# Attention probabilities turned on VectorE and exchanged through DRAM, instead of transposed on TensorE

### What is the reference?

```python
def attention(x, adj, Wq, bq, Wk, bk, Wv, bv):      # 8 heads of 64
    q, k, v = ((x @ W + b).reshape(b, n, H, HD) ...)
    scores = einsum('bihd,bjhd->bhij', q, k) / sqrt(HD)
    scores = scores + where(adj == 0, -1e9, 0)
    weights = softmax(scores, axis=-1)
    return einsum('bhij,bjhd->bihd', weights, v).reshape(b, n, H * HD)

h = maximum(layernorm(x), 0)
x = x + attention(h, adj, ...)
h = maximum(layernorm(x), 0)
x = x + norm_adj @ (h @ weight) + bias      # norm_adj: adj scaled by degrees
```

### What does the change do?

The exponential now writes back into its PSUM bank, and there are four score banks in place of two score and two transpose banks. VectorE transposes each 128x512 block of probabilities in 32x32 blocks into `blocks`. Each half head (two row blocks) is stored to DRAM and loaded again with the 32-row groups moved to other partitions, which completes the transpose, into `PTLO` (four buffers). ScalarE rounds the high part into `PTHI`, GpSimd subtracts in place to leave the low part, and TensorE weighs V by half heads, 256 columns at a time: half head k, which is row blocks 2k and 2k + 1 of the batch, in quarters 2k + 3 and 2k + 4. DMA issues, layer norm steps and GpSimd's additions move to other quarters, and `x` is loaded in four parts. The diff, cut:

```diff
-X1_STATS = ((1, 1), (1, 1), (1, 1), (1, 2))
-X1_APPLY = ((1, 3), (2, 0), (2, 0), (2, 1))
...
+X1_STATS = ((1, 3), (1, 3), (2, 0), (2, 0))
+X1_APPLY = ((2, 1), (2, 1), (2, 2), (2, 2))
...
+HALVES = 2 * HEADS
+def weighed(n):
+    return ((n - 3) // 2, (0, 1)) if n % 2 else (n // 2 - 2, (2, 3))
...
-        probs = sb("probs", [P, 2, TB, TOK])
-        PT = sb("PT", [P, TB, 2, TOK], F32R)
+        blocks = sb("blocks", [P, 2, 2 * DIM])
+        PTLO = sb("PTLO", [P, 4, 4, 2 * TB, 32], F32R)
+        PTHI = sb("PTHI", [P, 2, 2 * TB, 4, 32], F32R)
+        exchange = nc.dram_tensor("exchange", [4, 4, P, 2 * P], F32)
...
# SyncE
+            def store_blocks(b, k):
+                sp.wait_ge(turned, 2 * (HALVES * b + k + 1))
+                sp.dma_start(exchange[k % 4].rearrange("q (c b) e -> (q c) (b e)", b=4),
+                             blocks[:, k % 2]).then_inc(blocks_stored[k % 2], 16)
+            def load_blocks(b, k):
+                sp.wait_ge(blocks_stored[k % 2], 16 * (HALVES // 2 * b + k // 2 + 1))
+                sp.dma_start(PTLO[:, k % 4].bitcast(F32).rearrange("p q m r -> p q (m r)"),
+                             exchange[k % 4].rearrange("q p e -> p q e")).then_inc(blocks_loaded[k % 4], 16)
...
             def batch(b, first=False, last=False):
+                for n in range(HEADS * TB):
+                    if n % 2 == 0 and not (last and n // 2 + 1 >= HALVES):
+                        store_blocks(b, n // 2 + 1)
+                    if n % 2 == 1 and not (last and n // 2 + 1 >= HALVES):
+                        load_blocks(b, n // 2 + 1)
...
# TensorE
-                need(pe, exp_done, g - 1)
+                need(pe, turned, g - 3)
...
-            def turn(b, h, j):
...
-                for i in range(TB):
-                    mm = nc.tensor.transpose(turn_bank[j % 2][:, P * i:P * i + P],
-                                             probs[:, h % 2, i, P * j:P * j + P], ident[:])
...
-                for s in (HI, LO):
-                    mm = nc.tensor.matmul(o_bank[h % 2][:], VS[:, j, h].rearrange("p s d -> p (s d)"), PT[:, j, s],
-                                          start=(j == 0 and s == HI), stop=(j == TB - 1 and s == LO))
+                if n % 2:
+                    pe.wait_ge(pt_done, HALVES * b + k + 1)
+                for j in blocks_of_j:
+                    for s in (HI, LO):
+                        if s == HI:
+                            moving = PTHI[:, k % 2, 2 * j:2 * j + 2].rearrange("p i q r -> p (i q r)")
+                        else:
+                            moving = PTLO[:, k % 4, :, 2 * j:2 * j + 2].rearrange("p q i r -> p i q r")
+                        mm = nc.tensor.matmul(o_bank[h % 2][:, 256 * half:256 * half + 256],
+                                              VS[:, j, h % HEADS].rearrange("p s d -> p (s d)"), moving,
+                                              start=(j == 0 and s == HI), stop=(j == TB - 1 and s == LO))
...
# ScalarE
+                nc.scalar.activation(score_bank[i][:], score_bank[i][:], ACT.Exp, scale=-1.0,
...
+            def pt_hi_part(b, k):
+                act.wait_ge(blocks_loaded[k % 4], 16 * (HALVES // 4 * b + k // 4 + 1))
+                need(act, pv_done, HALVES * b + k - 1)
+                nc.scalar.copy(PTHI[:, k % 2].rearrange("p m q r -> p q m r"),
+                               PTLO[:, k % 4].bitcast(F32)).then_inc(pt_hi, 1)
...
# VectorE
-            def pt_lo_part(b, h, j):
-                dve.wait_ge(pt_hi, GB * b + TB * h + j + 1)
-                nc.vector.tensor_tensor(PT[:, j, LO], turn_bank[j % 2][:], PT[:, j, HI].bitcast(F32),
-                                        ALU.subtract).then_inc(pt_done, 1)
+            def turn(b, m):
+                k, i = m // 2, m % TB
+                if m % 2 == 0:
+                    need(dve, blocks_stored[k % 2], 16 * (HALVES // 2 * b + k // 2))
+                dve.wait_ge(exp_done, GB * b + m + 1)
+                to = blocks[:, k % 2].rearrange("p (b j i r) -> p b j i r", b=4, j=TB, i=2)
+                nc.vector.transpose(to[:, :, :, i % 2], score_bank[i][:].rearrange(
+                    "p (j c b) -> p b j c", j=TB, b=4)).then_inc(turned, 1)
...
+                        n = TB * h + q
+                        if not last or n + 3 < GB:
+                            turn(b, n + 3)
...
# GpSimd
+            def pt_lo_part(b, k):
+                pool.wait_ge(pt_hi, HALVES * b + k + 1)
+                nc.gpsimd.tensor_tensor(PTLO[:, k % 4], PTLO[:, k % 4].bitcast(F32),
+                                        PTHI[:, k % 2].rearrange("p m q r -> p q m r").bitcast(F32),
+                                        ALU.subtract).then_inc(pt_done, 1)
...
+                for n in range(HEADS * TB):
+                    if n % 2 == 1:
+                        pt_lo_part(b, n // 2)
```

More of the change, by code:

```diff
@@ L50 @@
          3, 3, 2, 3, 2, 3, 2, 3, 3, 3, 3, 3, 3, 3, 2, 2)
-X1_STATS = ((1, 1), (1, 1), (1, 1), (1, 2))
-X1_APPLY = ((1, 3), (2, 0), (2, 0), (2, 1))
-X1_HI = ((2, 0), (2, 1), (2, 1), (2, 2))
-X1_LO = ((2, 1), (2, 2), (2, 2), (2, 3))
-X_STATS = ((0, 0), (0, 0), (0, 0), (0, 3))
+X1_STATS = ((1, 3), (1, 3), (2, 0), (2, 0))
+X1_APPLY = ((2, 1), (2, 1), (2, 2), (2, 2))
+X1_HI = ((2, 2), (2, 2), (2, 3), (2, 3))
+X1_LO = ((2, 3), (2, 3), (3, 0), (3, 0))
+X_STATS = ((0, 3), (1, 1), (2, 0), (2, 1))
 X_APPLY = ((3, 1), (3, 2), (3, 3), (3, 3))
+X_LOAD = (0, 2, 4, 6)
 BEFORE = tuple(zip([("X", c, 0) for c in range(CB)] + [("K", 0, 0), ("Q", 0, 0)]
@@ L182, in gnn_layers @@
         turned, pt_hi, pt_done, pv_done = sem("turned"), sem("pt_hi"), sem("pt_done"), sem("pv_done")
+        blocks_stored = [sem(f"blocks_stored{s}") for s in range(2)]
+        blocks_loaded = [sem(f"blocks_loaded{s}") for s in range(4)]
         o_lower, o_done = sem("o_lower"), sem("o_done")
@@ L208, in _ @@
             for t in range(TB):
-                sp.dma_start(hn[:, t], x_rows[0, :, t]).then_inc(x0_loaded[t], 16)
-            sp.dma_start(probs[:, 0], wk.rearrange("(c p) n -> p c n", p=P)).then_inc(wk_loaded, 16)
-            sp.dma_start(probs[:, 1], wq.rearrange("(c p) n -> p c n", p=P)).then_inc(wq_loaded, 16)
+                sp.dma_start(hn[:, t], x_rows[0, :, t]).then_inc(x_loaded[t], 16)
+            wk_raw = blocks[:].rearrange("p s e -> p (s e)").rearrange("p (c n) -> p c n", c=CB)
+            sp.dma_start(wk_raw, wk.rearrange("(c p) n -> p c n", p=P)).then_inc(wk_loaded, 16)
+            sp.dma_start(res[:], wq.rearrange("(c p) n -> p c n", p=P)).then_inc(wq_loaded, 16)
             sp.dma_start(bk_cols[:], bk.rearrange("(c p) -> p c", p=P), allow_slow_non_contiguous=True).then_inc(cols_loaded, 16)
@@ L224, in double_k, with load_acc @@
                 sp.dma_start(KS[0:HD, p % 2, 1].bitcast(F32), KS[HD:P, p % 2, 1].bitcast(F32)).then_inc(k_doubled[p % 2], 16)
-            def load_acc(b):
-                for t in range(TB):
+            def load_acc(b, *rows):
+                for t in rows:
                     need(sp, h1_done, TB * (b - 1) + t + 1)
                     sp.dma_start(acc[:, t], x_rows[b, :, t]).then_inc(acc_loaded, 16)
[L232 to L235, removed]
@@ L237, in batch, with load_x @@
-            def batch(b, first=False, last=False):
[L238 to L251, removed]
+            def load_x(b, t):
+                if t == 0:
+                    sp.wait_ge(psum_ready["X"], CB * b)
+                sp.dma_start(hn[:, t], x_rows[b, :, t]).then_inc(x_loaded[t], 16)
@@ new lines, in store_row @@
+            def store_row(b, n):
+                sp.wait_ge(done["L"], 4 * b + n + 1)
+                sp.dma_start(out_rows[b, :, n], res[:, n]).then_inc(res_free, 16)
+            def batch(b, first=False, last=False):
+                for n in range(HEADS * TB):
[3 more added lines that the diff above has]
+                        load_blocks(b, n // 2 + 1)
+                    for t in range(TB):
+                        if X_LOAD[t] == n and not last:
+                            if first and t == 0:
+                                sp.wait_ge(psum_ready["A"], TB)
+                            load_x(b + 1, t)
+                    if n == 2:
+                        double_k(b, 1)
+                    if n == 5:
+                        double_k(b, 2)
+                    if n == 11 and not first:
+                        load_acc(b, 0, 1)
+                    if n == 12 and not first:
+                        load_acc(b, 2, 3)
+                    if n == 13:
+                        double_k(b, 3)
+                    if n == 25 and not last:
+                        double_k(b + 1, 0)
+                    if n in (21, 23, 27, 29) and not first:
+                        store_row(b - 1, (21, 23, 27, 29).index(n))
@@ L253, in _ @@
             double_k(0, 0)
+            sp.wait_ge(w_split, 2)
+            sp.dma_start(res[:], w1.rearrange("(c p) n -> p c n", p=P)).then_inc(w1_loaded, 16)
             sp.wait_ge(w_split, 3)
-            load_acc(0)
```

(94 more changed lines are left out.)

35 lines of the change are left out of this document (12 added, 23 removed).

### What does the profiler show before the change?

The page is one execution under the profiler, slowest core; times in us unless marked ns, Lnnn a source line. Parts: engine busy times, 40 slices in busy tenths (PEclk is TensorE's granted clock), DMA queues, the critical chain, the costliest instruction groups (busy, mean ns, idle before and its releaser), DMA issues.

```text
span 3363.7 us, 58922 instructions
## 1 busy us (share of the span) xinstructions
PE 3319.5 (99%) x18448; PEld 2800.0 (83%) x18448; DVE 2712.3 (81%) x5586; ACT 2107.8 (63%) x4369; POOL 560.8 (17%) x455
## 2 busy tenths in 40 slices
PE   7999999999999999999999999999999999999998
PEld 6788888888888888888888888888888888888886
DVE  7878888778887788887788877888778888778875
ACT  5766666666666666666666666666666666666663
POOL 0111111111211111111111111121111111111111
PEclk9999999999999999999999999999999999999999
DMA  4111122111121111211111211112111121111110
GB/s 132 36 55 55 34 59 62 44 50 44 50 62 44 56 44 43 62 52 53 52 38 56 62 44 50 47 47 62 44 56 48 39 62 53 53 50 41 52 51 26
DMA packets 78299, 173.91 MB, mean 52 GB/s; under 512 B 9920, under 2 KB 9920, under 8 KB 78272
## 3 DMA queue, kind: packets, MB, share of 16 engines
q1 hardware_dynamic: 78272, 173.58, 17.6%
HBM read 72.88 MB, written 33.55 MB: 32 GB/s over the span
## 4 chain that ended last, share of the span: by engine, by line
PE 96%; DVE 2%; issue 1%; ACT 0%; DMA 0%; POOL 0%; SPq 0%; POOLq 0%; DVEq 0%; ACTq 0%
PE group_bank L269 52%; PE score_bank L325 14%; PE o_bank L353 14%; PE turn_bank L336 13%; PE group_bank L313 2%; PE o_bank L361 2%; DVE score_bank L595 0%; PE turn_bank L269 0%; DVE H L644 0%; DVE PT L600 0%; DVE KS L572 0%; DVE osum L608 0%; DVE QS L572 0%; DVE hn L639 0%; DVE acc L639 0%
## 5 line engine op out<-in xcount | busy, mean ns | idle before, releaser
L460 ACT ACTIVATE probs<-score_bank,nmin 128x512 f32<-128x512 f32 x1024 | 704.9, 688 | 787.5 <-DVE nmin L595 716.1
L595 DVE CUSTOM_DVE_ANT_0 score_bank<-score_bank,mask 128x512 f32<-128x512 f32 x1024 | 713.8, 697 | 386.1 <-PE score_bank L325 373.5
L353 PE MATMUL o_bank<-PT,VS 128*128 128x512 f32 x2048 | 726.2, 436 | 0.2
L600 DVE TENSOR_TENSOR PT<-turn_bank,PT 128x512 fp32r<-128x512 f32 x1024 | 702.2, 686 | 8.6 <-ACT PT L467 8.6
L467 ACT CAST PT<-turn_bank 128x512 fp32r<-128x512 f32 x1024 | 599.6, 586 | 127.9 <-PE turn_bank L336 109.1
L325 PE MATMUL score_bank<-KS,QS 128*128 128x512 f32 x2048 | 653.7, 401 | 5.5 <-DVE QS L572 5.1
L336 PE MATMUL turn_bank<-ident,probs 128*128 128x128 f32 x4096 | 613.9, 272 | 6.0 <-DVE PT L600 4.3
L336 PEld LDWEIGHTS turn_bank<-ident,probs 128*128 128x128 f32 x4096 | 496.9, 140 | 115.2 <-DVE PT L600 11.1
L325 PEld LDWEIGHTS score_bank<-KS,QS 128*128 128x128 f32 x2048 | 375.5, 189 | 83.6 <-DVE QS L572 6.0
L269 PEld LDWEIGHTS group_bank<-WV,hT 128*128 128x128 f32 x3072 | 396.9, 189 | 25.3
L792 POOL TENSOR_TENSOR acc<-acc,osum 128x512 f32<-128x512 f32 x128 | 166.0, 1297 | 1508.0 <-DVE osum L617 1503.6
(11 more groups left out here) (69 smaller groups left out, 3160.8 us busy)
## 6 DMA issues: line engine op xcount, KB each, us to landing
KS<-KS SPq DMA_DIRECT2D x256, 256.0 KB, 3.7
acc<-in_x_dram SPq DMA_DIRECT2D x128, 256.0 KB, 2.7
out_dram<-res SPq DMA_DIRECT2D x128, 256.0 KB, 2.0
hn<-in_x_dram SPq DMA_DIRECT2D x31, 1024.0 KB, 5.3
hn<-in_x_dram SPq DMA_DIRECT2D x4, 256.0 KB, 3.1
probs<-in_L_gnn_Wk_dram SPq DMA_DIRECT2D x1, 1024.0 KB, 7.5
probs<-in_L_gnn_Wq_dram SPq DMA_DIRECT2D x1, 1024.0 KB, 10.1
mask<-in_adj_dram SPq DMA_DIRECT2D x1, 1024.0 KB, 11.1
```

Source lines behind the costliest of these rows:

```text
L353: mm = nc.tensor.matmul(o_bank[h % 2][:], VS[:, j, h].rearrange("p s d -> p (s d)"), PT[:, j, s], start=(j == 0 and s == HI), stop=(j == T ...
L460: nc.scalar.activation(probs[:, h % 2, i], score_bank[i % 2][:], ACT.Exp, scale=-1.0, bias=nmin[:, h, i:i + 1], accum_out=sums[:, h, i:i + ...
L595: nc.vector.tensor_tensor_reduce(score_bank[i % 2][:], score_bank[i % 2][:], mask[:, i], 1.0, 3.4e38, ALU.add, ALU.min, nmin[:, h, i:i + 1 ...
L600: nc.vector.tensor_tensor(PT[:, j, LO], turn_bank[j % 2][:], PT[:, j, HI].bitcast(F32), ALU.subtract).then_inc(pt_done, 1)
```

### How fast was the old version?

| | |
|---|---|
| profiled execution | span 3363.7 us, first to last instruction; the timed runs took 3366.01 to 3367.01 us |
| TensorE busy | 3319.5 us, 99% of the span |
| VectorE busy | 2712.3 us, 81% |
| ScalarE busy | 2107.8 us, 63% |
| GpSimd busy | 560.8 us, 17% |
| chain of waits | TensorE 96%, VectorE 2% |
| of the chain, by line | L269 (large products) 52%, L325 (scores) 14%, L353 (weighing) 14%, L336 (transposes of probabilities) 13% |
| granted TensorE clock, 1500 to 1600 us | 1.00 |
| DMA | 173.91 MB, mean 52 GB/s |

### What was predicted before the run?

TensorE, busy 99% of the span, was taken as the bound: 3,367 - 450 us of transposes = 2,917, plus 70 us for late blocks, a crowded VectorE and a longer tail, gave 2,990 us, range 2,910 to 3,160.

### Did it help?

Run time went up by 12.3%.

The changed kernel takes 3780.56 us (3777.28 to 3786.21, 4 runs) where the kernel before takes 3366.94 us: 1.1231 times the time, 95% interval 1.1215 to 1.1247. It is 414 us slower; 2,990 us was predicted.

A forecast was written before the change was run, and what follows sets the result against it.

The forecast's parts named there:

- the floor of 2,917 us: On TensorE: 1,024 sets of transposes at 0.44 us, 450 us, leave its 3,367 us; products with V count as equal.
- VectorE's 2,712 us: VectorE swaps 1,024 subtractions of 0.686 us for block transposes at 0.69; its total stays, 93% of the new span.
- 70 us for late blocks, a crowded VectorE and the tail: Allowance of 70 us added to the floor for late blocks, a crowded VectorE and a longer tail.
- forecast to fit, with queues and little slack: 512 stores and 512 loads, 537 MB, add 1,830 us of DMA; 83% of the new span with the rest.
- the 8 assumed: A store and a load of the exchange take 8 us of about 17 us between scores and weighing.
- The named way to a slower kernel: If 1 KB packets cost as much as 2 KB, exchange DMA needs 2,970 us beside 592: about 3,560 us; slower 0.06.
- the forecast's own sum: DMA time of the whole kernel: 592 us of present transfers and 1,830 us more for the exchange.
- 0.69 us estimated: Each VectorE block transpose of 128x512 takes the same as the subtraction it replaces, 0.69 us.
- 1,330 estimated: GpSimd's 512 subtractions of 128x1024, at twice the 1.297 us of its add, take 1,330 us more.

### Why was the prediction wrong?

**The main cause.** TensorE was not the only limit. Of the 864 us by which the kernel missed the floor of 2,917 us that TensorE's remaining work gives, 255 go when the exchange through DRAM is left out; 609 stay, because TensorE then runs into VectorE. In the stretch from a batch's first K product to the second layer's first product, 39.7 us of about 103, VectorE was already busy 36.9 us beside TensorE's 39.6 before the change, so the 5.3 us of transposes taken from TensorE there could win little. In the changed kernel TensorE gets ahead of VectorE's list, which is worked through in order and takes turns with ScalarE, and waits at the stretch's end, 6.6 us a batch, for the low parts of the second layer's input. The stretch grew to 50.9 us. With the exchange left out it took 44.3 us and the kernel 3,526 us. With three quarters of the columns of VectorE's transposes left out as well, VectorE had 4.7 us less work in the stretch, and it became 4.2 us shorter: 40.1 us, the kernel 3,343 in one run. Of these 40.1 us VectorE's work and its waits for ScalarE make 39.7, and TensorE's work 34.1. So VectorE's list sets the length of this stretch. In none of the runs without TensorE's transposes whose trace was cut in this way was it shorter than before the change.

About half of the 609 us lies in the rest of the batch, which without the exchange took 64.7 us where 54.8 of TensorE's work were left. VectorE was busy only 50.9 us there. TensorE was idle 3.3 us and busy 6.6 us longer than its work had taken, at a mean granted clock of 0.93 after 1.00; this part begins right behind the wait of 6.6 us.

**The step that failed** is the one that set TensorE's remaining work, 2,917 us, as the floor and put VectorE's 2,712 us beside it as 93% of the new span, with 70 us for late blocks, a crowded VectorE and the tail. That share is a mean. Stretch by stretch VectorE had 36.9 of 39.7 us and then 47.2 of 63.6. The average hid a stretch with hardly any slack, and the 70 us stand against 621 us of new idle time on TensorE and 246 us of longer busy time at a lower clock.

**The exchange** was forecast to fit, with queues and little slack. Its transfers land in 3.7 and 4.0 us, 7.7 against the 8 assumed, and it costs 255 us, of which 193 go when only a quarter of its bytes is moved. The products with V hardly waited for the exchanged probabilities, 19.2 us in all. Most of what can be named is the wait of the scores for the copies of K between the two halves of the partitions, 235 us, which is 6.7 without the exchange. The copies land in 5.8 us instead of 3.7. On a queue of their own they still take 5.1; the wait falls to 133 us, other waits grow, and the kernel takes 3,773 us.

**The named way to a slower kernel**, DMA engines full at 3,560 us because a 1 KB packet costs as much as one of 2 KB, gave the right side for a reason that did not hold: their packets take 59.9% of the span, 2,265 us, less than the 2,420 of the forecast's own sum. What the chain of waits of the changed kernel holds is the landing of stores, loads and K copies, 27% of the span.

**The clock** had no term in the sum. After a wait of 6.5 us four products with V took 0.85 us instead of 0.47, which is the lower of TensorE's two levels, 1.2 GHz instead of 2.4; the mean granted clock fell from 0.997 to 0.915. The Trainium skill, "TensorE: Matmul & The Clock Gate", Part 1, says that a TensorE that has idled is throttled to half its clock; the trace agrees, with these 0.85 and 0.47 us.

**What was right.** TensorE no longer does the transposes, and the products with V in halves cost the same 0.47 us. A block transpose takes 712 ns (0.69 us estimated), GpSimd's subtractions 1,224 us in all (1,330 estimated). GpSimd does get in VectorE's way: the scaling of acc took 534 to 550 ns before and up to 2,004 after, as the two rows below show (min, median, max), before the change and then after it. In each of 31 batches of the changed kernel the two scalings that start while a GpSimd subtraction runs take 1.87 to 2.46 us together, the other two 0.99 or 1.00.

```profile
...
L639 DVE TENSOR_SCALAR acc<-acc,mv,rstd x128: 534/540/550, 156.3 to 3334.5; 128x512 f32<-128x512 f32 x128
...
```

```profile
...
L674 DVE TENSOR_SCALAR acc<-acc,mv,rstd x128: 533/544/2004, 185.7 to 3751.3; 128x512 f32<-128x512 f32 x128
...
```

The Trainium skill, "SBUF — State Buffer", section "SBUF: two separate sides", says that VectorE and GpSimd share a port pair that one instruction holds to its end; the trace agrees, with a scaling of 2,004 ns beside a subtraction of 2.40 us.

**What stays open** is how the loss that the exchange doesn't explain divides between VectorE's amount of work, its turns with ScalarE, the later steps of the second layer norm, and the lower clock that follows the waits. Without the exchange, transposing only a quarter of the columns won 183 us, and transposing each block a quarter of a head later won 44. With the exchange in place the first of these won only 92. Writing the low parts of the second layer's input a quarter earlier, with the same work, won nothing (3,535 us): TensorE's wait for them, 212 us in all, became one for the split of the last K product, 164 us. In the kernel before, moving the second layer norm's steps two quarters later, and nothing else, lost 84 us. The parts don't add up: a wait that was taken away came back in part at another entry of the same lists, as with these 212 and 164 us. GpSimd's delay of the scalings was seen, but not tested by itself, and the changed kernel with the norm's steps at their old quarters was not run.

### What carries over to other kernels?

Before work is moved off a full engine, read the busy times of all engines in each stretch of the repeated body, not over the span: where a second engine is nearly as busy (here 36.9 of 39.7 us, beside 81% over the span), taking work from the first alone gives little there. Lists that take turns several times a quarter set a time that no engine's busy share shows, so moving steps later in them (84 us here, with nothing else changed) needs slack that can be read only at the place where the full engine needs the result. Count for each new wait of some microseconds on TensorE also the slower products after it.

### What did the runs show of the hardware?

- Moving the K copies to a second DMA queue hardly sped them up beside the exchange (5.1 us, from 5.8), while cutting the exchange's bytes to a quarter in the same queue did (3.7 us).
- A 32x32-block transpose on VectorE from PSUM takes 712 ns for 128x512 and 316 ns for 128x128: a quarter of the columns is 44% of the time.
- Beside 621 us of added idle time TensorE needed 246 us more of busy time for the same products; four of them took 0.85 us after a wait and 0.48 us at a later quarter, and the granted clock was 0.90 in the stretch that holds the long wait for the K copies, 1.00 in the same stretch before.
